# Row-maximum split on GpSimd instead of VectorE, an earlier second input, and new instruction orders in a fused mixer, attention and feed-forward kernel

**Trace summary.** The page is one execution under the profiler, slowest core; times in us unless marked ns, Lnnn a source line. Parts: engine busy times, 40 slices in busy tenths (PEclk is TensorE's granted clock), DMA queues, the critical chain, the costliest instruction groups (busy, mean ns, idle before and its releaser), DMA issues. The chain is left out here.

```text
span 722.1 us, 14135 instructions
## 1 busy us (share of the span) xinstructions
PE 608.0 (84%) x4483; PEld 377.7 (52%) x4490; DVE 577.1 (80%) x1051; ACT 382.9 (53%) x729; POOL 434.6 (60%) x475
## 2 busy tenths in 40 slices
PE   4366889898989999998989899998967983898397
PEld 3244646565757566665757566665644442332143
DVE  3576587898888898989898998989849665699786
ACT  1351445454555556464555556464525445688694
POOL 5222566776677768786877868786637564576100
PEclk9666899999999999999999999999989897799699
DMA  8318255252617071635437071634254200000024
GB/s 217 94 38 196 89 118 143 34 164 44 170 37 192 15 203 47 157 112 92 150 55 190 20 198 52 152 117 88 90 86 135 43 2 0 0 1 0 1 88 146
DMA packets 95461, 68.22 MB, mean 94 GB/s; under 512 B 5056, under 2 KB 95168, under 8 KB 95424
## 3 DMA queue, kind: packets, MB, share of 16 engines
q1 hardware_dynamic: 95424, 67.75, 36.8%
HBM read 38.11 MB, written 29.36 MB: 93 GB/s over the span
## 5 line engine op out<-in xcount | busy, mean ns | idle before, releaser
L1527 DVE TENSOR_REDUCE nm<-rg 128x2 f32<-128x512 f32 x256 | 165.9, 684 | 36.6 <-PE rg L490 34.1
L1159 ACT ACTIVATE pr<-ex 128x512 f32<-128x512 f32 x256 | 138.3, 593 | 66.2 <-PE ex L490 65.0
L1938 POOL TENSOR_TENSOR pair<-pr 128x1024 f32<-128x1024 f32 x64 | 150.4, 2357 | 21.0 <-ACT pr L1159 20.9
L490 PE MATMUL rg<-kst,qst 96*128 96x256 bf16 x512 | 94.6, 282 | 9.3 <-DVE nm L1527 4.8
L490 PE MATMUL ex<-qst,kst 98*128 98x256 bf16 x512 | 80.1, 278 | 6.2 <-DMA qst<-mrow 5.8
L490 PE MATMUL osum<-pr,vs 128*32 128x256 f32 x1024 | 76.2, 391 | 1.2 <-DVE tt L1555 1.1
L490 PEld LDWEIGHTS rg<-kst,qst 96*128 96x128 bf16 x512 | 39.2, 99 | 60.6 <-DVE nm L1527 40.0
L490 PE MATMUL gen<-ewt,ekv 128*128 128x256 f32 x256 | 64.8, 400 | 1.6 <-POOL ekv L1930 1.2
L490 PEld LDWEIGHTS ex<-qst,kst 98*128 98x128 bf16 x512 | 46.4, 98 | 29.5 <-ACT pr L1159 10.2
L1567 DVE RECIPROCAL yw<-yw 128x256 f32<-128x256 f32 x32 | 56.1, 1753 | 1.1
L490 PEld LDWEIGHTS gen<-ewt,ekv 128*128 128x128 f32 x256 | 48.6, 199 | 11.1 <-DVE rest L1578 1.5
(11 more groups left out here) (144 smaller groups left out, 1269.1 us busy)
## 6 DMA issues: line engine op xcount, KB each, us to landing
split_scratch<-spl SPq DMA_DIRECT2D x32, 384.0 KB, 2.9
qst<-split_scratch SPq DMA_DIRECT2D x32, 384.0 KB, 5.9
kst<-split_scratch SPq DMA_DIRECT2D x32, 384.0 KB, 7.6
split_scratch<-spl SPq DMA_DIRECT2D x32, 256.0 KB, 3.0
xts<-in_xt SPq DMA_DIRECT2D x16, 256.0 KB, 2.9
xns<-in_xn SPq DMA_DIRECT2D x16, 256.0 KB, 3.1
split_scratch<-spl SPq DMA_DIRECT2D x32, 128.0 KB, 2.0
out_h<-x2t SPq DMA_DIRECT2D x8, 512.0 KB, 2.9
```

The source lines that it names most:

```text
L490: return nc.tensor.matmul(o, a, b, start=start, stop=stop)
L1159: nc.scalar.activation(pr[:, u % 4, 2 * half:2 * half + 2, :], ex[:, half, :], ACT.Exp, scale=float(FH) ** -0.5).then_inc(S["exp_done"], 1)
L1527: nc.vector.tensor_reduce(nm[:, b[1] % 2, j // 4 % 2, c:c + 2], rg[:, n % 2, :].rearrange("p (s k) -> p s k", s=2), AX.X, ALU.max, negate= ...
L1938: nc.gpsimd.tensor_tensor(ps2[:, m % 2], pr[:, 2 * m % 4], pr[:, 2 * m % 4 + 1], ALU.add).then_inc(S["pair_ready"], 1)
```

**Old kernel.**

| what | value |
|---|---|
| time, median of 3 | 724.21 us (718.51 to 724.63) |
| profiled execution, its own time | 723.84 us |
| its span, mean granted TensorE clock | 722.1 us, 0.936 |
| busy in the span: TensorE, VectorE, GpSimd, ScalarE | 608.0, 577.1, 434.6, 382.9 us |
| TensorE's wait for the second block's input (`xts`), in the head | 7.8 us, once |
| VectorE in the split's 10 instructions between 512 and 600 us | 6.95 us |
| GpSimd, one instruction on 128x2 (`var`) | 192 ns mean |

**Task.**

```python
# x: (16, 64, 256, 4); each layer works on (16, 256, 256)
def _L0_tok_ref(...):                  # mixer
    q, k, v = proj(Wq_w, Wq_b), proj(Wk_w, Wk_b), proj(Wv_w, Wv_b)
    ew, ek = jnp.exp(w_bias * local_mask), jnp.exp(k)
    num = jnp.einsum('ts,nsd->ntd', ew, ek * v)
    den = jnp.einsum('ts,nsd->ntd', ew, ek)
    y = jax.nn.sigmoid(q) * num / den
    h = y @ out_w + out_b + _flatten(x)
    return layernorm(h) * ln_g + ln_b

def _L0_attn_ref(x, ...):              # F = 16 columns per half head
    scores = jnp.einsum('bqhif,bkhif->ibhqk', qs, ks_) * F ** -0.5
    atts = jax.nn.softmax(scores, axis=-1)
    att = atts[0] - diff_weight * atts[1]
    o = jnp.einsum('bhqk,bkhe->bqhe', att, vs)
    rms = jax.lax.rsqrt(jnp.mean(o * o, axis=(-2, -1), keepdims=True) + eps)
    return ((o * rms * norm_w).reshape(b, s, e) @ Wo.T + bo) * (1.0 - diff_weight)

def _L0_ffn_ref(x, ...):               # fake quantisation, one scale for all of x
    xq = _act_fake_quant(x, clip_x[0])
    gate = jnp.einsum('bsh,ih->bsi', xq, _weight_fake_quant(w_gate))
    up = jnp.einsum('bsh,ih->bsi', xq, _weight_fake_quant(w_up))
    h = _act_fake_quant(jax.nn.silu(gate) * up, clip_down[0])
    return jnp.einsum('bsi,hi->bsh', h, _weight_fake_quant(w_down))

h = _L0_tok_ref(x, ...)
h = h + _L0_attn_ref(_layernorm(h), ...)
h = h + _L0_ffn_ref(_layernorm(h), ...)
```

**Change tried.**

`split_max` leaves VectorE's orders and comes into GpSimd's, with two semaphores in place of VectorE's own chain. The second block's input, the norm's gain and bias and two attention weights are loaded in front of the feed-forward weights, the values' weight behind them; in each loop round the stacks of a block are loaded first, and the next block's parts are written in the same round. In the head, TensorE's transposes of the feed-forward weights stand in front of the first key projection. In all orders the steps are permuted, most PSUM banks of `gen` are exchanged (0 and 1), and `rest_of`, `third_norm` and `add_attention` stand elsewhere. The feed-forward layer is the same.

```diff
                     sp.dma_start(obb[:], every(ob, E)).then_inc(W["out_b"], 16)
-                    sp.dma_start(raw[2], rows(wd)).then_inc(s_wf[2], 16)
...
+                    sp.dma_start(gbb[:, 0, :], every(lng, E)).then_inc(W["norm"], 16)
+                    sp.dma_start(gbb[:, 1, :], every(lnb, E)).then_inc(W["norm"], 16)
+                    load_x(B[1])
+                    sp.dma_start(wqs[:], rows(wq)).then_inc(W["qkv"], 16)
+                    sp.dma_start(wks[:], rows(wk)).then_inc(W["qkv"], 16)
+                    sp.dma_start(raw[2], rows(wd)).then_inc(s_wf[2], 16)
                     for n, w in ((0, wg), (1, wu)):
...
                     def tick(t, ring):                       # SyncE
 
-                        b0, b2, b3 = [back(t, age) for age in (0, 2, 3)]
-                        write_parts(b2)
-                        load_x(b0)
-                        max_row(b3, 1)
+                        next1, b1, b2 = [back(t, age) for age in (-1, 1, 2)]
                         load_stacks(b2)
                         max_row(b2, 0)
+                        load_x(next1)
+                        write_parts(b1)
+                        max_row(b2, 1)
...
                         keys_values(ring, B[1])              # TensorE, head
-                        project_out(B[0], 0)
+                        project_out(B[0], 1)
+                        pe.wait_ge(S["h0_ready"], at(B[0], 1, 1))
+                        turn_x1(B[0], 1)
                         turn_weights(0)
-                        pe.wait_ge(S["h0_ready"], at(B[0], 1, 1))
-                        turn_x1(B[0], 0)
-                        project_q(B[0], 0)
-                        pe.wait_ge(S["y_ready"], at(B[0], 2, 1))
-                        project_k(B[0], 1)
                         turn_weights(1)
+                        project_q(B[0], 1)
+                        turn_weights(2)
+                        pe.wait_ge(S["y_ready"], at(B[0], 2, 2))
+                        project_k(B[0], 0)
                         queries(ring, B[1])
-                        turn_weights(2)
...
-                    def split_max(ring, b, g):               # VectorE
-
-                        last = ring.plan[f"max {8 * g + 7}", b[1]][1]
-                        ve.wait_ge(S["ring_drained"], ring.drained(last))
-                        part = nm[:, b[1] % 2, :, g * SLOTS:(g + 1) * SLOTS]
-                        link(nc.vector.tensor_copy(nmh[:, g, :, 0, :], part))
-                        nc.vector.tensor_tensor(nmh[:, g, :, 1, :], part, nmh[:, g, :, 0, :], ALU.subtract
-                                                ).then_inc(S["max_split"], 1)
...
                         drain_values(ring, b0)               # VectorE, tick
+                        rest_of(b1, 0, 1)
                         drain_max(ring, b2, 13)
-                        rest_of(b1, 0, 0)
                         drain_max(ring, b2, 14)
                         drain_max(ring, b2, 15)
-                        rest_of(b1, 1, 1)
-                        split_max(ring, b2, 1)
+                        rest_of(b1, 1, 0)
                         combine(b3, 1)
                         mix(b0, 0, 1)
                         mix(b0, 1, 0)
+                        third_norm(b4)
                         combine(b2, 0)
-                        first_norm(b0, 0)
+                        first_norm(b0, 1)
...
-                        split_max(ring, b1, 0)
                         second_norm(b0)
...
-                        add_attention(b3, 1)
                         drain_max(ring, b1, 11)
                         drain_max(ring, b1, 12)
-                        third_norm(b3)
                         largest(b4)
+                        add_attention(b3, 0)
...
+                    def split_max(ring, b, g):               # GpSimd
+
+                        last = ring.plan[f"max {8 * g + 7}", b[1]][1]
+                        pool.wait_ge(S["ring_drained"], ring.drained(last))
+                        part = nm[:, b[1] % 2, :, g * SLOTS:(g + 1) * SLOTS]
+                        stand(pool)
+                        nc.gpsimd.tensor_copy(nmh[:, g, :, 0, :], part).then_inc(S["max_rounded"], 1)
+                        pool.wait_ge(S["max_rounded"], at(b, 2, g + 1))
+                        nc.gpsimd.tensor_tensor(nmh[:, g, :, 1, :], part, nmh[:, g, :, 0, :], ALU.subtract
+                                                ).then_inc(S["max_split"], 1)
...
                     def tick(t, ring):                       # GpSimd
 
                         b0, b1, b2, b3, b4 = [back(t, age) for age in (0, 1, 2, 3, 4)]
...
+                        scales_of(1, b1, "ln2")
+                        root_mean_square(b4)
+                        keep(b1)
+                        pair_sum(b3, 3)
                         join(b3, 0)
...
+                        weigh_values(ring, b0)
                         residual_bias(b0)
...
+                        low_part(b1, 0)
+                        split_max(ring, b2, 1)
+                        low_part(b1, 1)
+                        pair_sum(b2, 0)
+                        join(b3, 1)
+                        pair_sum(b2, 1)
                         scales_of(2, b4, "ln3")
...
+                        pair_sum(b2, 2)
+                        scales_of(0, b0, "ln")
+                        first_affine(b0)
+                        split_max(ring, b1, 0)
```

More of the change, by code:

```diff
@@ L163 @@
          ("max 11", 1), ("max 12", 1)]
-LAST_FILLS = [("max 13", 13), ("max 14", 13), ("kv first", 15), ("kv second", 15), ("max 15", 13), ("q first", 15),
[1 row of a table removed]
+LAST_FILLS = [("max 13", 13), ("kv first", 15), ("kv second", 15), ("q first", 15), ("q second", 15), ("max 14", 13),
[1 row of a table added]
               ("max 4", 14), ("max 5", 14), ("max 6", 14), ("max 7", 14), ("turn 0", 14), ("max 8", 14),
@@ L383, in _ @@
[L383 to L395, removed]
@@ new lines, in _ @@
+                    sp.dma_start(ewt[:], rows(wbt)).then_inc(W["bias"], 16)
+                    sp.dma_start(msk[:], rows(maskt)).then_inc(W["bias"], 16)
+                    sp.dma_start(xns[:, 0], xn[0].rearrange("(k p) l -> p k l", p=P)).then_inc(s_xn[0], 16)
+                    sp.dma_start(obb[:], every(ob, E)).then_inc(W["out_b"], 16)
+                    for h in range(NK):
+                        sp.dma_start(ows[h * FD:(h + 1) * FD], outw[h * P:(h + 1) * P, :].rearrange("(r d) e -> d r e", r=2)
+                                     ).then_inc(W["out_w"], 16)
@@ new lines, in _ @@
+                    sp.dma_start(gbb[:, 0, :], every(lng, E)).then_inc(W["norm"], 16)
[4 more added lines that the diff above has]
+                    sp.dma_start(raw[2], rows(wd)).then_inc(s_wf[2], 16)
+                    for n, w in ((0, wg), (1, wu)):
+                        sp.dma_start(raw[n][:, 0:NI - 1, :], rows(w[0:P * (NI - 1), :])).then_inc(s_wf[n], 16)
+                        sp.dma_start(raw[n][0:ROWS[-1], NI - 1, :], w[P * (NI - 1):I, :]).then_inc(s_wf[n], 16)
@@ new lines, in _ @@
+                    sp.dma_start(wvs[:], rows(wv)).then_inc(W["qkv"], 16)
+                    sp.dma_start(dwb[:, 0:1], every(dwt, 1)).then_inc(W["wo"], 16)
+                    sp.dma_start(wos[:], rows(wo)).then_inc(W["wo"], 16)
+                    sp.dma_start(nws[:], nw.rearrange("k p -> p k"),
+                                 allow_slow_non_contiguous=True).then_inc(W["wo"], 16)
+                    sp.dma_start(bob[:], every(bo, E)).then_inc(W["wo"], 16)
+                    for j, c in enumerate((clipx, clipd)):
+                        sp.dma_start(clip[:, j:j + 1], every(c, 1)).then_inc(W["clip"], 16)
@@ L741, in head @@
                         maximum(ring, B[0], 7)
+                        maximum(ring, B[0], 8)
+                        maximum(ring, B[0], 9)
+                        turn_row(ring, B[0], 0)
+                        keys_values(ring, B[2])
                         pe.wait_ge(S["h0_ready"], at(B[1], 1, 1))
[L743 to L746, removed]
+                        turn_x1(B[1], 1)
@@ L755, in head @@
+                        queries(ring, B[2])
+                        pe.wait_ge(S["y_ready"], at(B[1], 2, 2))
+                        project_k(B[1], 0)
+                        pe.wait_ge(S["qk_rest"], at(B[1], 2, 1))
+                        mixed(B[2], 0, 1)
                         scores(B[0], 0)
-                        queries(ring, B[2])
+                        maximum(ring, B[0], 12)
                         pe.wait_ge(S["qk_rest"], at(B[1], 2, 2))
-                        mixed(B[2], 0, 1)
+                        mixed(B[2], 1, 0)
@@ L770, in head @@
                         maximum(ring, B[0], 14)
+                        attend(B[0], 2)
                         maximum(ring, B[0], 15)
-                        pe.wait_ge(S["h0_ready"], at(B[2], 1, 1))
-                        project_v(B[1], 0)
-                        maximum(ring, B[1], 0)
```

(206 more changed lines are left out.)

645 lines of the change are left out of this document (272 added, 373 removed), and 26 rows, old and new, of tables (FIRST_FILLS, LAST_FILLS).

**Predicted.** TensorE was taken to set the pace, busy 309.1 of 329 us in the loop, which could give back at most 19.9 us. Loop, head and tail gains sum as 724.2 - 12 - 4 - 4 = 704 us, range 689 to 723.

**Effect.** The edit saved 5.3% of the run time.

The changed kernel takes 682.96 us (median of 4 runs, 682.46 to 684.62), the kernel before 722.1 us in the same comparison: ratio 0.947, 95% interval 0.944 to 0.950. The forecast was 704 us, with 689 us as the lower end of its range; the gain is about twice the forecast one. Some executions of a kernel take a per cent or more longer than its others; the ratios here compare the faster executions, the medians are over all.

What follows compares the result with a forecast made beforehand.

Steps and rivals of the forecast that it cites:

- The loop: Ten blocks: moving the split ends its stretching by pair sums; 12 us of TensorE's 15.9 us wait counted as won.
- the estimate: In the loop, GpSimd gets 40 small split instructions, 10 to 14 us, which its 87 us of idle time hold.
- The slower way: Loop: each of 20 splits stands behind a 2.35 us pair sum, 47 us waiting; 747 us in all; slower 0.09.
- The head: 0 to 80 us: the 7.8 us wait for the second input goes, later feed-forward weights cost some; net gain 4 us.
- The tail: 512 to 600 us: TensorE idle 15.6 us, the split's 10 instructions take 7.0 us; gain 4 us.
- The feed-forward part: Feed-forward part of the kernel: claimed to be unchanged.

**Why the prediction was wrong.**

The change took the kernel from 722.1 to 683.0 us, 39 us; the prediction had counted 20: 12 in the loop of ten blocks, 4 each in the head in front of it and in the tail behind it. The direction held, the size did not: the terms for head and tail failed, and the new orders of the engines, which were given no price, brought the largest part.

**Main cause of the measured outcome.** The new orders of the engines are the largest part: alone, with the split still on VectorE and the loads in the old sequence, they bring the time to 703.1 us, ratio 0.973, so 2.7 of the 5.3%. The early loads (second input, norm and two attention weights in front of the feed-forward weights) add 0.9% on top (0.973 to 0.964), GpSimd as the place of the split another 1.7% (0.964 to 0.947); undone in the other sequence the two give the same 0.9 and 1.7. By the ratios alone the rank is not certain, as the split moved alone in the old orders gives 0.979, and the intervals overlap (0.967 to 0.980 and 0.972 to 0.987). By stages it is: the orders alone take 19.3 us off head, loop and tail together, the split alone 11.5. The prediction priced the split and the load and gave the orders nothing.

**The loop: the cause was right, and 12 us came out by luck.** The step said that TensorE's 15.9 us of waiting for the split, bounded by 19.9 us of idle time, were VectorE's instructions stretched by GpSimd's pair sums, and that 12 us would be won by moving the split, as some waiting behind pair sums or affine steps would stay. With the split alone moved, the loop fell from 329.1 to 317.1 us: 12.0. But of the wait for the split nothing stayed; instead TensorE waited 7.4 us, 0.4 before, for ScalarE's normalised values, and its own busy time was 3.0 us shorter. The new orders alone give nearly the same loop, 317.9 us, since in them the split no longer falls beside a pair sum (7.56 us of VectorE for 40 instructions, 27.37 before). The two are two cures of one wait and do not add up; together the loop is 313.3 us, and 3.6 us of idle time are left to TensorE. In the kernel before, the subtraction, both of whose inputs lie in SBUF, took 2.27 us beside a 2.35 us pair sum and 0.18 us at the median, and the row maxima, read from PSUM, took 0.68 us on average in both kernels. The Trainium skill's page "SBUF — State Buffer", section "SBUF: two separate sides", says that VectorE and GpSimd share one pair of ports, which an instruction of VectorE with two SBUF inputs or in a two-port mode and one of GpSimd lock against each other for their whole length. The trace agrees with that rule in these numbers.

**GpSimd's load and order: the estimate was high, the fear not met.** The split was put at 10 to 14 us of GpSimd in the loop; it took 8.29 (196 and 218 ns each). The slower way, a split behind a pair sum at each of 20 places for 747 us, did not occur: TensorE waited 1.0 us for the split in the whole span. In neither order that was run does a split of the loop stand right behind a pair sum, so what that would cost was not measured.

**The head: the failing step was its term of 4 us.** The step looked at the first 80 us: it set the 7.8 us that TensorE waits for the second input against later weights and against weight transposes that precede the first key projection, and kept 4; for the rest of the head, 80 to 183 us, it counted nothing. The head is 13.4 us shorter. TensorE's first transpose of a split comes at 68.5 us instead of 77.2, 8.8 us earlier, and the stretch behind it is 4.6 us shorter.

With the loads alone put back in the old sequence, the changed kernel's head is 8.8 us longer (178.4 against 169.6), and that first transpose comes at 77.5 us. So the loads were worth 8.8 us, more than twice the term. It is not the wait alone: 3.5 of the 8.8 us are idle time of TensorE, and 5.3 its own busy time, which the prediction did not reckon with, for the same 956 matmuls at a mean granted clock of 0.88 against 0.90. The later weights cost nothing that could be seen, because VectorE's new order mixes the first block before it looks at a weight. In the old order the same loads gave nothing that can be told from zero (726.4 us, ratio 0.997, interval 0.992 to 1.002): VectorE waited 3.0 us longer for the down weight there, and TensorE 6.7 us for the mixed values in place of 7.8 for the input. And the split weighs in the head too: on VectorE the changed head is 4.8 us longer (174.4) with its first transpose at 68.8 us, so this part lies where the prediction counted nothing. Orders alone leave the head at 182.9 us, as before.

**The tail: the failing step was its term of 4 us, which looked only at the split's 7 us.** It is 12.1 us shorter; the split alone gave nothing there (96.8 us against 96.3), the orders alone 8.0 (88.3), and the split on top of them another 4 to 5 (84.2). What the prediction had not looked at was one transfer of 8 KB, the negated row maxima of block 13's second head group, that stood in the queue behind 1.5 MB of stack loads (the query and key parts of block 14): TensorE waited 5.8 us for it, and its granted clock was 0.50 when it resumed. With that one row sent first and nothing else changed, the old tail took 89.7 us, 6.6 less. With the split alone moved, TensorE waited 3.1 us less for the split in the tail and 2.4 us more for such rows. The changed kernel is rid of the wait by other means: it too sends the row behind these loads, but issues it 7.7 us after the last of them, and TensorE has other work until it reads it. Nor was idle time the whole of it, as the prediction had it: of the 12.1 us, 8.9 were TensorE's idle time (21.7 to 12.8), and 3.2 its own busy time (74.6 to 71.4 us), while the mean clock rose from 0.91 to 0.98.

**The feed-forward part: right.** It takes 113.7 us before and 113.9 after.

Not settled: whether mixing in front of the weights is the one exchange that lets the early loads count in the head, and which exchange in the orders frees the tail of its wait, was not isolated; nor was it how much of the 8.0 us that the orders give in the tail is that wait.

**What to carry to other kernels.**

When a change has a named part and a reordering of everything, price the reordering by the waits it can take away, stage by stage: here a list of what TensorE waited for in head and tail held the 5.8 us transfer and the 7.8 us load, and runs on just these gave 6.6 us (the row sent first) and 8.8 us (the early loads, under the new orders). A tiny instruction whose maximum is ten times its median was here a collision with another engine's long one, and moving it in time cured the loop of that as well as moving it to another engine; do not count both. A saving that leaves a neighbour's order as it was (an earlier load in front of an order that waits for another load first) can come to nothing, and be worth its wait and more once the order fits. A term that comes out on the number can still be two errors that cancel: look whether the wait that it names went, and what stands in its place.

**What the runs showed of the hardware.**

- A subtraction on 128x16 elements takes 176 ns on VectorE, 218 ns on GpSimd, and up to 2.27 us on VectorE while GpSimd runs a 128x1024 addition of 2.35 us. The narrowing copy in front of it, with one SBUF input, is stretched as well, to 1.64 us at most in the kernel before and 2.31 us with the new orders alone. VectorE's reciprocal of 128x256 from SBUF to SBUF never is (1752 to 1754 ns in 32 instructions of the kernel before, most of them beside GpSimd instructions of more than 1 us).
- After one wait of 5.8 us TensorE's granted clock was 0.50, its lower level of 1.2 GHz, in the five microseconds in which it resumed, and 1.00 there without the wait; the tail was 6.6 us shorter without it. In the head, the same 16 matmuls took 2.08 us at 0.50 behind a wait of 6.1 us and 1.16 us at 1.00 without it. So the work behind such a wait ran slower here, on top of the wait's own length.
- A transfer of 8 KB issued behind 1.5 MB of loads in the same queue kept TensorE waiting until 7.8 us after its issue (524.8 to 532.6 us); issued in front of them, it caused no wait. The Trainium skill's page "DMA: Bandwidth & Descriptors", section "Queues, rings and completion order", says that each DMA engine takes the descriptors of a ring in order. The trace agrees with that in these two runs.
